# One VectorE step per gather: the first 88 gathers of a decoder's last stage are paced by its second chain of layers

## The diff under test

Each of the first 88 gathers waits for one named step of VectorE in the second chain: 22 steps in each of the four layers, in the order in which VectorE counts them. `AT_ONCE` is the number of gathers that go after each wait. The 89th gather and all behind it have no such wait.

```diff
@@ -3006,6 +3006,7 @@
+AT_ONCE = 1
@@ -3214,6 +3215,9 @@
+        paces = [(e, 1, i) for i in range(LAYERS) for e in ("var1", "h1", "hT1", "rotq", "rotk", "rin", "qv", "qin", "state", "prod0", "prod1",
+                                                            "y0", "prod2", "prod3", "y1", "y2", "yT0", "y3", "yT1", "var3", "h2", "hT2")]
+
         @block.gpsimd
         def _(pool):
             for t in range(NT):
@@ -3222,6 +3226,9 @@
                 if t >= 4:
                     pool.wait_ge(vector_done, by_dve("used", t - 4))
                 for j in range(HN):
+                    turn = (t * HN + j) // AT_ONCE
+                    if j % AT_ONCE == 0 and turn < len(paces):
+                        pool.wait_ge(vector_done, by_dve(*paces[turn]))
                     nc.gpsimd.indirect_dma_start(line[:, t % 4, j, :], None, lines_of,
                                                  bass.IndirectOffsetOnAxis(ap=index[:, t, j:j + 1], axis=0)).then_inc(gathered[t % 4], 16)
```

## The program it belongs to

```python
q = x @ Wq + bq
pos = where + q @ Woff + boff             # 16 heads x 5 sampling points for each token
lo, frac = floor(pos), pos - floor(pos)
kv = (1 - frac) * lines[lo] + frac * lines[lo + 1]   # keys and values of a head, 8 numbers each
score = softmax(sum(q * kv.k) * 8 ** -0.5)           # over the 5 points
x = x + sum(score * kv.v) @ Wo + bo
```

## Where the time went without the edit

| what | value |
|---|---|
| median of 3 runs | 5677.02 us |
| lowest, highest | 5673.78, 5684.57 us |
| the profiled execution's own time | 5694.38 us |
| its span | 5692.3 us |
| busy in the span: TensorE, VectorE, ScalarE, GpSimd | 4175.7, 3751.5, 2481.8, 766.8 us |
| TensorE's mean granted clock | 0.858 of full speed |

### One profiled run, no edit

The page is one execution under the profiler, slowest core; times in us unless marked ns, Lnnn a source line. Parts: engine busy times, 40 slices in busy tenths (PEclk is TensorE's granted clock), DMA queues, the critical chain, the costliest instruction groups (busy, mean ns, idle before and its releaser), DMA issues. The chain is left out here.

```text
span 5692.3 us, 98479 instructions
## 1 busy us (share of the span) xinstructions
PE 4175.7 (73%) x37548; PEld 1592.6 (28%) x37548; DVE 3751.5 (66%) x10221; ACT 2481.8 (44%) x3155; POOL 766.8 (13%) x988
## 2 busy tenths in 40 slices
PE   5956899951599999999975999999988575611124
PEld 2333344431312222222242222222224433310002
DVE  5544666545698999998345999999953466641113
ACT  2522566613336666666611477777781011100001
POOL 0000000000200000000002000000000002777772
PEclk9967999965779999999976899999998787855557
DMA  0020000004501112111004011111101500000000
GB/s 14 1 67 10 12 12 12 5 15 185 180 19 29 32 32 79 29 31 32 5 3 146 17 33 32 35 34 33 32 13 16 174 1 5 14 13 13 13 13 9
DMA packets 139838, 206.39 MB, mean 36 GB/s; under 512 B 50877, under 2 KB 103452, under 8 KB 137630
## 3 DMA queue, kind: packets, MB, share of 16 engines
q1 hardware_dynamic: 97758, 181.68, 11.6%
q0 software_dynamic: 20480, 10.53, 1.1%
q10 hardware_dynamic: 21128, 7.88, 0.6%
HBM read 152.65 MB, written 47.35 MB: 35 GB/s over the span
## 5 line engine op out<-in xcount | busy, mean ns | idle before, releaser
L1531 ACT ACTIVATE probs<-ps 128x1024 f32<-128x1024 f32 x1632 | 1580.3, 1022 | 615.9 <-PE ps L1469 614.2
L1557 DVE CUSTOM_DVE_ANT_0 junk<-ps,mask 128x512 bf16<-128x512 f32 (+1 forms) x1664 | 1056.5, 679 | 112.4 <-PE ps L1432 73.1
L1557 DVE CUSTOM_DVE_ANT_0 junk<-ps,nothing 128x512 bf16<-128x512 f32 (+1 forms) x1664 | 1027.0, 677 | 47.6 <-PE ps L1432 44.7
L1432 PE MATMUL ps<-kturned,qturned 49*64 49x512 bf16 (+3 forms) x5642 | 906.2, 395 | 107.3 <-DVE maxima L1557 40.8
L1485 PE MATMUL ps<-probs,vstack 128*18 128x512 f32 x6528 | 875.3, 600 | 0.0
L3225 POOL DMA_INDIRECT line<-table,index x640 | 619.7, 968 | 682.7 <-DVE index L3598 487.9
L1469 PE MATMUL ps<-qturned,kturned 52*64 52x512 bf16 x6528 | 597.4, 391 | 6.6 <-ACT probs L1531 5.0
L1432 PEld LDWEIGHTS ps<-kturned,qturned 49*64 49x64 bf16 (+1 forms) x5642 | 236.4, 102 | 1094.6 <-DVE maxima L1557 709.8
L3352 PE MATMUL ps<-ident,attended 128*128 128x128 f32 x8 | 3.8, 474 | 512.2 <-DVE attended L3622 512.2
L1456 PE MATMUL ps<-maskT,split 64*128 64x512 bf16 x1632 | 321.6, 384 | 0.0
L1469 PEld LDWEIGHTS ps<-qturned,kturned 52*64 52x64 bf16 x6528 | 186.7, 105 | 340.8 <-issue 255.4
(11 more groups left out here) (720 smaller groups left out, 4878.9 us busy)
## 6 DMA issues: line engine op xcount, KB each, us to landing
vstack<-values_heads SPq DMA_DIRECT2D x128, 229.5 KB, 4.8
raw<-in_mask_BxSxS_if SPq DMA_DIRECT2D x8, 3202.0 KB, 14.1
kturned<-keys_parts SPq DMA_DIRECT2D x384, 54.0 KB
kturned<-keys_parts SPq DMA_DIRECT2D x384, 48.0 KB
table<-lines SPq DMA_DIRECT2D x51, 256.0 KB, 3.0
line<-table,index POOLq DMA_INDIRECT x640, 2.3
keys_parts<-parts SPq DMA_DIRECT2D x24, 384.0 KB, 2.7
values_heads<-vall SPq DMA_DIRECT2D x2, 3456.0 KB, 11.9
```

Of the source, the lines that this page charges most:

```text
L1432: last = nc.tensor.matmul(ring(e)[part, 0:hi - lo], qturned[rows, h % 3, m * P + part.start:m * P + part.stop], kturned[rows, h % 2, lo:hi ...
L1531: nc.scalar.activation(probs[:, u % slots].rearrange("p b n -> p (b n)"), k.ps[:, bank:bank + 2, :].rearrange("p b n -> p (b n)"), ACT.Exp ...
L1557: nc.vector.tensor_tensor_reduce(junk[:, at % RING, 0:hi - lo], ring(e)[:, 0:hi - lo], lost, 1.0, -3.0e38, ALU.subtract, ALU.max, maxima[: ...
```

## Timing with the edit

New time over old: 1.0182, so slower.

| | before | after |
|---|---|---|
| median | 5681.91 us (8 runs, 5673.78 to 5688.6) | 5785.15 us (8 runs, 5778.25 to 5790.16) |
| ratio to before | | 1.0182, 95% interval 1.0171 to 1.0194 |
| the profiled execution's own time, its span | 5694.38, 5692.3 us | 5781.32, 5779.2 us |

The kernel became 103 us slower (5785.15 - 5681.91 = 103.2), 1.8%, with an interval well clear of 1. The two profiled spans differ by only 86.9 us, because the stages ahead of the change, the same in both, happened to take 14.3 us less in the execution profiled after.

What follows compares the result with a forecast made beforehand. The prediction took GpSimd's gather queue alone to set the end after the second chain. It summed 5677 + 105 (late 88th gather) + 2 (later rate) - 1 (less contention) = 5783 us, range 5774 to 5792 us.

Steps and rivals of the forecast that it cites:

- a delay of the queue reaches the end in full: After the second chain, GpSimd's back-to-back gathers alone set the end, so any delay not made up reaches it whole.
- The 88th gather would start 105 us late: In the second chain's last layer: the 88th gather waits until 4998.3 us instead of starting at about 4893.4.
- later rate: 84 gathers that used to run inside the second chain now take 1.279 us each instead of 1.257, 2 us more.
- less contention: In the second chain: VectorE loses a little contention with GpSimd, worth perhaps 1 us of the chain.
- The waits for the second index and for free buffers: In the gather queue: these waits ended early before the change and still do, adding nothing.
- The strongest way out: Gathers after the 88th: crowded descriptors thin out, about 1.08 us each instead of 1.275, time stays about 5677; same 0.02.

## Looking back

### Why the prediction was right

The main cause of the 103 us is the lost head start of a saturated queue. In the change, the 88th gather starts 4982.38 - 4769.1 = 213.3 us after the first index; before, it started 4893.21 - 4783.4 = 109.8 us after it. That makes 103.5 us, and the queue behind it has no idle time in which to make them up: no gather behind the 88th has more than 0.31 us of idle time ahead of it, in either kernel. With one single wait left, ahead of the 88th gather, the kernel took 5784.55 us, the same as with all 88 (5785.15); with the 88 waits kept but pointed at steps already passed it took 5686.4 us, beside 5684.31 without them.

The prediction had 5783 us, in a range of 5774 to 5792, and 5785.15 was measured. That the two are only 2 us apart is partly luck. It forecast 106 us on top of 5677, the median of the first three runs of the kernel before; eight runs put that at 5681.91, 5 us higher, and the loss was 103, 3 us lower. Point by point:

- GpSimd alone sets the end once the chain is over, so a delay of the queue reaches the end in full. Right: the last gather starts 101.1 us later after the index, and what follows it takes 95.0 us where it took 94.9. At other doses it held as well: with two gathers for each step the last gather was 7.0 us late and the kernel 9 us slower (ratio 1.0015, 1.0005 to 1.0024); with no gather ahead of the second index it was 236.0 us late and the kernel 235.5 us slower.
- The 88th gather would start 105 us late, its step found in the timeline of before. Right: 103.5 us. The chain came to this step 1.9 us sooner than before (4981.3 + 0.8 - 4769.1 = 213.0 us after the index, where 4998.3 - 4783.4 = 214.9 was expected).
- The gathers behind it would run at a slower later rate and add 2 us. Missed: the 552 intervals behind the 88th gather took 5684.15 - 4982.38 = 701.8 us, and 5597.44 - 4893.21 = 704.2 before, so this term was -2 us and not +2. The two rates of before differ as said (1.257 us inside the chain, 1.279 behind it), but mostly by single gathers of over 2 us, which in every trace start only after the second index and whose number changes: six before, 7.4 us over the usual 0.94 together, and four with the change, 4.9 us. With no gather inside the chain the whole queue ran behind it, also with four of them, at (5831.5 - 5021.9)/639 = 1.267 us. What makes these gathers long stays open.
- The chain would gain 1 us from less contention. Of the right size for VectorE's busy time: 162.59 us of the chain before, 161.70 with the change. The 1.9 us by which the chain came sooner to the 88th gather's step, and the 3.6 us by which the whole of it was shorter (244.3 and 240.7), are not shown to be contention: most of the 3.6 lies in the second layer, which had a granted clock of 0.78 in place of 0.71, as in a kernel with nearly the full rate of gathers, and the first four layers of the first chain, beside which no kernel gathers, scattered from 208.3 to 212.7 us over the traces of six kernels.
- The waits for the second index and for free buffers ended early and still would. Right: behind the 88th gather only the 0.3 us of issue is seen.
- The strongest way out, crowding among the gathers that thinning would cure, so that the last 552 need only 1.08 us each, had no part: they took 701.8/552 = 1.271 us each, and the median of a gather was 946 ns, against 944, and 944 again with the queue empty until the chain was done.

The misjudged terms, 4 us for the later rate and 1 for the chain, are small beside a sum of 106.

On the page: the Trainium skill, Perfetto Trace Analysis, What "DMA-bound" means, lists as one kind of bound the issuing engine's own track solid with DMA instructions, which is descriptor generation and not movement. The traces agree in the shares: before, GpSimd is busy 0.94 of every 1.27 us and has the next gather 0.3 us later, while the DMA engines are busy 0.08 to 0.09 of the time during the second chain.

### What to carry to other kernels

When a queue is saturated (it always has a next transfer to issue) and sets the end later, its idle time is priced from its first instruction on, also where another engine still bounds the work: compare when the last held instruction starts with when it would have started, and count nothing for the holds before it. Pacing cost nothing here that can be seen where each wait had been met beforehand. Two gathers per step, about what the queue can take, cost 9 us, most of it for the first step, which came 7.6 us after the time at which the queue could have started; one per step, half of that rate, cost 103 us. Count from a mark inside the program, here the first index; it stood 14.3 us apart in the two profiles before the change had any part.

### What the runs showed of the hardware

A wait whose value is already reached cost GpSimd's queue nothing that can be seen: 88 of them left the last gather 812.0 us after the index, against 814.0.

A gather of 128 short lines kept its median of 944 ns whether VectorE worked beside it or waited, but VectorE didn't keep all of its own. Its groups while it makes the second index (operation, shapes, count, busy us, mean ns), with gathers running, before:

```profile
L3476 DVE TENSOR_SCALAR hb<-x_sb,both,inv 128x128 f32<-128x128 f32 x3 | 1.2, 396 | 0.1
...
L3592 DVE TENSOR_SCALAR t<-t 128x320 f32<-128x320 f32 x1 | 0.6, 572 | 0.0
L3594 DVE TENSOR_TENSOR frac<-t 128x320 f32<-128x320 f32 x1 | 0.6, 557 | 0.0
...
L3597 DVE TENSOR_TENSOR t<-t,head_row 128x320 f32<-128x320 f32 x1 | 0.5, 494 | 0.0
```

and the same work (six lines further down in the file) in the kernel without a head start, where no gather runs yet:

```profile
L3482 DVE TENSOR_SCALAR hb<-x_sb,both,inv 128x128 f32<-128x128 f32 x3 | 1.0, 346 | 0.1
...
L3603 DVE TENSOR_TENSOR t<-t,head_row 128x320 f32<-128x320 f32 x1 | 0.5, 493 | 0.0
...
L3600 DVE TENSOR_TENSOR frac<-t 128x320 f32<-128x320 f32 x1 | 0.5, 491 | 0.0
...
L3598 DVE TENSOR_SCALAR t<-t 128x320 f32<-128x320 f32 x1 | 0.3, 326 | 0.0
```

With gathers running, the operation with one tensor input on line 3592 takes 572 ns instead of 326, and the three on line 3476 take 396 instead of 346 on average. This hits single instances: other operations of the same form keep their 326 ns beside the gathers, and the median on line 3476 is 346 to 347 ns in both. Of the two with two tensor inputs one stays at 493 to 494 ns, and the other goes from 491 to 557. Over the whole second chain VectorE is busy 2.3 us longer with gathers than without (162.59 and 160.28 us), and about 2 of them are in operations with one tensor input. The Trainium skill, SBUF — State Buffer, Who interferes with whom, says that VectorE's copies, casts and tensor_scalar operations in a two-port mode and GpSimd block each other, and that the one that issues first holds the shared ports. The traces agree for the larger part of the stretching; the 66 ns of the one with two inputs are outside of these kinds. The other direction, GpSimd held up by VectorE, stayed small here: in the kernel before, the longest of the 172 gathers beside the four layers of the second chain, up to 5000 us, took 1150 ns.
